# Router logits as four partial products side by side, added by one folding matmul

### Which function is being tuned?

```python
x = x + tanh(g_xattn) * attention(layernorm(x), ctx)
xn = layernorm(x)
logits = einsum('bsd,ed->bse', xn, gate_w) + gate_b     # d = 512, e = 32
probs = softmax(logits, axis=-2)                        # over the tokens
vals, idx = top_k(probs over the tokens, 8)
...
x = x + tanh(g_ffn) * experts(xn)
```

### What was edited?

The four K chunks (`c`) of the logits are no longer accumulated in one group of 32 columns: each goes to its own 32 partitions of `M`. ACT copies all 128 to `lg_parts`; after the projection of the same slot, PE multiplies `lg_parts` by `fold` (a stack of four 32 x 32 identities), which adds the four parts. ACT reads the sum, with the bias, in slot 0 of the next step, ahead of `take_v`. In slot 1 `spread` still waits for `lg_out`, as before.

```diff
+        lg_parts = sb("lg_parts", [P, T])
...
 # ACT
                     if s in (13, 14) and fin:
                         i = s - 13
-                        after(act, lg_mm, b - 1)
+                        after(act, part_mm, b - 1)
...
                     if s == 15 and fin:
-                        q = (k - 1) % GB
-                        after(act, lg_mm, b)
+                        after(act, part_mm, b)
+                        after(act, lg_mm, b - 1)
+                        copy(lg_parts[:], M[:, 0:T]).then_inc(part_out, 1)
+                    if s == 0 and has(b, 2, B + 2):
+                        q = (k - 2) % GB
+                        after(act, lg_mm, b - 1)
                         if q == 0:
                             after(act, r_dve, N_RDVE * g)
-                        nc.scalar.activation(lg[E * q:E * q + E, :], M[E * q:E * q + E, 0:T], ACT.Identity,
+                        nc.scalar.activation(lg[E * q:E * q + E, :], M[E * q:E * q + E, T:2 * T], ACT.Identity,
                                              bias=gb[E * q:E * q + E, :]).then_inc(lg_out, 1)
...
 # PE, slot 15: the logits, then the projection project(w_v, cT, i, half, v_mm), then the fold
                         for c in range(KC):
-                            last = mm(M[E * q:E * q + E, 0:T], gwT[:, c, :], x2T[:, c, :], start=(c == 0),
-                                      stop=(c == KC - 1))
-                        last.then_inc(lg_mm, 1)
+                            last = mm(M[E * c:E * c + E, 0:T], gwT[:, c, :], x2T[:, c, :], start=True, stop=True,
+                                      skip_group_check=True)
+                        last.then_inc(part_mm, 1)
...
+                    if s == 15 and fin:
+                        after(pe, part_out, b)
+                        mm(M[E * q:E * q + E, T:2 * T], fold[:], lg_parts[:], start=True, stop=True,
+                           skip_group_check=True).then_inc(lg_mm, 1)
```

More of the change, by code:

```diff
@@ L331, in attention_and_routing @@
         res = sem("res")
-        lg_mm, lg_out = sem("lg_mm"), sem("lg_out")
+        lg_mm, lg_out, part_mm, part_out = sem("lg_mm"), sem("lg_out"), sem("part_mm"), sem("part_out")
         r_max, r_exp, r_dve, r_t, r_tout, r_m, r_mout, r_mt, r_mtout = (
```

### Where does the old version spend its time?

How to read it: one execution, slowest core, us unless ns; L and a number is a source line. 1 busy time by engine, 2 the same in 40 slices (tenths; PEclk the granted TensorE clock), 3 DMA queues, 4 the chain that set the end, 5 groups by cost and what they waited for, 6 DMA issues and landing times. The chain is left out here.

```text
span 2251.1 us, 41843 instructions
## 1 busy us (share of the span) xinstructions
PE 1960.7 (87%) x13886; PEld 1347.7 (60%) x13886; DVE 1243.8 (55%) x2501; ACT 971.1 (43%) x3127; POOL 160.1 (7%) x196
## 2 busy tenths in 40 slices
PE   5999999999999999999999999977766776767676
PEld 4888878888888888788877888742111111111122
DVE  5778777877787778777877887651000000000134
ACT  3666666666566666665666666641000000000000
POOL 1001010010010001001101001000000000000000
PEclk8999999999999999999999999988888788888889
DMA  5565656565556456556556556769999999999979
GB/s 162 140 151 148 144 132 155 138 156 123 149 150 152 122 143 156 142 125 146 153 136 152 123 144 146 205 235 380 422 422 422 422 423 422 422 423 422 401 253 385
DMA packets 138012, 520.34 MB, mean 231 GB/s; under 512 B 26333, under 2 KB 27357, under 8 KB 104894
## 3 DMA queue, kind: packets, MB, share of 16 engines
q1 hardware_dynamic: 117270, 460.82, 63.4%
q0 software_dynamic: 11840, 40.25, 5.5%
q10 hardware_dynamic: 8704, 16.78, 1.9%
HBM read 344.99 MB, written 38.40 MB: 170 GB/s over the span
## 5 line engine op out<-in xcount | busy, mean ns | idle before, releaser
L469 ACT ACTIVATE pr<-S,negmax 128x256 f32<-128x256 f32 x1024 | 476.7, 472 | 505.5 <-DVE negmax L645 441.5
L645 DVE TENSOR_REDUCE negmax<-S 128x2 f32<-128x512 f32 x512 | 350.7, 685 | 200.2 <-PE S L777 199.2
L787 PE MATMUL TP<-ident,pr 128*128 128x128 f32 x2048 | 307.4, 273 | 0.2
L787 PEld LDWEIGHTS TP<-ident,pr 128*128 128x128 f32 x2048 | 236.6, 140 | 1.5 <-issue 1.5
L1043 PE MATMUL OP<-ring,hT 128*32 128x512 f32 x1024 | 169.8, 823 | 74.2 <-DMA ring<-L_ffn_w_in 70.1
L738 PE MATMUL A<-xT,w_q 128*128 128x256 f32 x1536 | 218.6, 292 | 6.6 <-issue 5.1
L777 PE MATMUL S<-k_stack,q_stack 128*128 128x256 f32 x1024 | 210.7, 287 | 10.0 <-issue 5.5
L1026 PE MATMUL HP<-ring,m 128*32 128x512 f32 x1024 | 160.5, 777 | 66.6 <-DMA w2b<-L_ffn_w_in 65.3
L738 PE MATMUL A<-cT,w_k 128*128 128x256 f32 x1536 | 215.8, 290 | 2.8 <-DVE cT L598 2.8
L747 PE MATMUL A<-w_o,oT 128*128 128x512 f32 x768 | 209.5, 408 | 0.6 <-DVE oT L636 0.6
L747 PE MATMUL A<-w_v,cT 128*128 128x512 f32 x768 | 209.0, 408 | 0.0
(11 more groups left out here) (115 smaller groups left out, 2234.0 us busy)
## 6 DMA issues: line engine op xcount, KB each, us to landing
ring<-L_ffn_w_in SPq DMA_DIRECT2D x256, 1024.0 KB, 25.9
q_stack<-qk SPq DMA_DIRECT2D x512, 128.0 KB, 2.4
k_stack<-qk SPq DMA_DIRECT2D x512, 128.0 KB, 2.3
xt<-x_in SPq DMA_DIRECT2D x32, 512.0 KB, 3.6
ct<-ctx_in SPq DMA_DIRECT2D x32, 512.0 KB, 3.8
x<-x_in POOLq DMA_DIRECT2D x32, 512.0 KB, 5.2
y_out<-x POOLq DMA_DIRECT2D x32, 512.0 KB, 3.2
xr<-y_out SPq DMA_DIRECT2D x32, 512.0 KB, 12.4
```

The costliest lines, as they stand in the source:

```text
L469: last = nc.scalar.activation(pr[:, s % 2, q, :], S[s % 2][:, T * q:T * q + T], ACT.Exp, bias=negmax[:, s % 2, q:q + 1], accum_out=den[:, ...
L645: nc.vector.reduce_max(negmax[:, s % 2, :], S[s % 2][:, :].rearrange("p (q t) -> p q t", q=TT), axis=AX.X, negate=True).then_inc(maxed, 1)
L787: last = turn(TP[hh % 2][:, T * kt + P * qt:T * kt + P * qt + P], pr[:, hh % 2, qt, P * kt:P * kt + P], ident[:])
```

### How fast was the old version?

| what | value |
|---|---|
| median of 3 runs | 2255.39 us |
| span of the profiled execution | 2251.1 us |
| PE matmul, busy | 1960.7 us, 87%, x13886 |
| DVE, busy | 1243.8 us, 55% |
| ACT, busy | 971.1 us, 43% |
| logits matmuls in the trace (L862) | x256, 379 ns median each |
| logits copied out by ACT (L541) | x32, 466 ns median |
| waits of that copy for the matmuls | 21.2 us in 32 times |

### What was expected?

PE was taken to bound the attention stage; 3 to 8 us saved over 32 steps, less 2 to 4 us if DVE's waits reach PE, left 2 to 3 us expected: 2252.5 us, range 2240 to 2263 us.

### What happened to the run time?

Run time went up by 1.3%.

The changed kernel took 2284.12 us (median of 4 runs, 2283.08 to 2285.39) against 2255.35 us for the kernel before (median of 4, 2252.31 to 2255.76): ratio 1.0129, 95% interval 1.0115 to 1.0144. It is 29 us slower. The span of the profiled execution is 2283.8 us, before 2251.1 us.

A forecast was written before the change was run, and what follows sets the result against it.

The forecast's parts named there:

- PE sets the pace: Attention stage: PE is busy for 196.71 of 200 us, so what it saves or waits counts in each of 32 steps.
- The logits and the fold save PE 0.65 to 0.8 us a step: Logits on PE: 1.84 us falls to about 0.55 us, and the added fold with filling takes 0.5 to 0.65 us.
- The fold's own wait costs nothing: PE after the projection: ACT's copy has the parts there by about 725.5 us, when the projection also ends.
- The late read stalls the spreading by 0.55 us: Slots 0 and 1: ACT's logits read ends at 729.98, PE began spreading at 729.58; stall 0.4 us plus hand-over.
- the low end of the forecast: Net of PE's saving and the late read's stall: 0.1 to 0.25 us saved a step, 3 to 8 us over 32.
- Once in four steps DVE waits too: Slot 0, before DVE reduces the logits: row maximum up to 1 us late; 2 to 4 us comes back if reaching PE.
- The slower side: Strongest way to a loss: fold waits 0.3 us for its copy, routing steps lose 1 us each, about 2264 us; slower 0.20.

### Why was the prediction wrong?

Forecast was 2252.5 us, level with the kernel before or a little under it; measured were 2284.12 us, 29 us more than before (ratio 1.0129, 1.0115 to 1.0144).

The main cause is the loop's backward jump on PE. The fold is the last thing that PE does in a step, and it waits for ACT's copy, so PE's instruction stream comes to the jump late: the block of instructions at the loop's head is fetched only 0.1 to 0.6 us after the fold has ended, with nothing left to run. Four such jumps made PE idle for 22.3 us instead of 7.9 us (10.3 us of the growth in the stall ahead of the loop's first score, 4.1 us in a second one that hangs on where the loop's code begins) and dropped the clock to 1.2 GHz at each, for 6.8 to 10.2 us; the four steps with a jump grew by 22.2 us. With the fold left out of the step ahead of the jump and of all steps outside the loop, so that also the loop's code began where it had been, the changed kernel took 2262.9 us (the kernel before, beside it, 2256.7) and these four steps 183.4 us, as before the change (184.6). With the loop written out in both kernels they differed by 3.5 us (2242.5 against 2238.9).

Point by point:

- *PE sets the pace, so what PE saves or waits counts in each step.* Right.
- *The logits and the fold save PE 0.65 to 0.8 us a step.* Nearly: 0.63 us (2.70 us from the start of the logits to the next score, before 3.33).
- *The fold's own wait costs nothing, because the parts are there when the projection ends.* This is the step that failed. As a wait for data it cost nothing, the fold followed the projection at once. But PE's stream stood still at it, and what came behind it was a jump. A single wait put at that place in the kernel before, for a copy that had ended 1.1 us before PE ran dry, cost 11 us (2267.6 against 2256.7) with idle time of 15.3 us at the jumps in place of 7.9. The 0.2 to 0.9 us ahead of the first score behind a jump stood in the trace of before, under "issue", and was passed over: it was the visible rest of a fetch that 2.1 to 2.7 us of queued work had mostly hidden. The fetch and the clock were put at nothing in the sum.
- *Not considered: where the added code puts the loop.* The seven folds ahead of the loop are 28 instructions (two loads and two matmuls each). They moved the loop's first instructions towards the end of a 16 KB block, so that the second stall came after 3 matmuls of the loop and not after 16. Shifting the kernel before by 28 instructions, with nothing else changed, cost 9.5 us (2266.2 against 2256.7) and lengthened the second stall from 1.0 to 1.6 us to 2.6 to 2.9 us.
- *The late read stalls the spreading by 0.55 us.* Right: 0.53 us in the step read, and 0.55 us in the median of the 25 steps without a jump. With the saving it gives 0.1 us a step, the low end of the forecast.
- *Once in four steps DVE waits too, 0.3 to 0.5 us of it reaching PE.* About right: between 430 and 1400 us DVE waited 5.0 us in five times for that read, up to 1.0 us each, where the kernel before shows no such wait. The seven routing steps took 48.1 to 48.9 us (median 48.4) against 47.1 to 49.0 (median 47.7); with the loop written out in both kernels they took 0.5 us more each.
- *The slower side.* It was put down to the fold waiting for its copy and longer routing steps, 2264 us. The sum is low by its own terms: 32 times 0.3 us and 8 times 1 us against 3 to 8 us saved give 2265 to 2270 us. Neither the jump nor the clock was in it, so the range to 2263 us had nothing to hold the outcome.

The other steps up to the last logits took 14.0 us more. Of these 9.7 us stand in PE's waits for the second norm, 18.5 us against 8.8, where DVE's smallest operations ran beside POOL's addition for 1.0 to 1.2 us instead of 0.16, the load ahead of that addition having landed 1.57 us later in the step. Whether PE's instruction fetches delay that load is open. In the changed kernel loads with such a fetch near their start took 6.5 us against 5.0, and twelve had one, four before; but with the loop written out ten loads had one in the kernel before and nine in the changed one, with only 8.0 and 8.6 us of these waits. Whether the change, freed of all this, is worth nothing or costs its 3.5 us is open: it is within what those runs resolve.

### What carries over to other kernels?

Before a wait is placed at the end of a loop's body, look what the engine has queued behind it when it jumps: here 2.1 to 2.7 us of queued matmuls hid most of a fetch after which the next matmul came 2.9 to 3.5 us later, and a wait that cost nothing for its data exposed it. Read the small "issue" gaps at a loop's head as the visible part of such a fetch, and count the jump, the fetch behind it and the clock that falls after them into the sum. When a change adds instructions ahead of a loop, a control run with the loop written out, or shifted by as many idle instructions, tells the change from its place in the code; here writing the loop out brought 16 us to the kernel before, more than the change could have.

### What did the runs show of the hardware?

- The block fetch on PE's path is 16 KB; at the jumps of the two kernels the next matmul came 2.2 to 3.5 us after its start. At each jump there were two, one for the loop's head and one for the block after it, and the second was not started ahead of time: it began 4.0 to 4.4 us behind the first in the kernel before and 3.4 to 4.0 us in the changed one, in both 0.5 to 1.3 us after the loop's first matmul. Straight code showed no such stall: with the loop written out, there was none between 430 and 1400 us.
- 28 added instructions that only hold waits already met are enough to move 2255 us of work by 0.37% (0.20 to 0.55).
- Two stalls of 2.9 to 3.5 and 2.2 to 2.4 us with 0.6 to 1.0 us of matmuls between them brought the granted clock to 0.50 for 6.8 to 10.2 us; so did, with a wait ahead of the jump in the kernel before, one of 3.4 to 4.1 us (for 3.4 to 6.8 us), and, with the loop's code shifted, one of 2.6 to 2.9 us alone at two jumps (for 3.4 and 6.8 us). Stalls of 0.2 to 1.6 us did not.
- Four float32 products in four column groups of one bank took 0.57 us, in one group 1.84 us.
